# A four-layer graph network: the 17-tap convolution by even and odd places for two graphs at a time, with other work moved between engines

**Profiler page.** One profiled execution on the slowest core, in us unless ns is written; L12 is line 12 of the kernel. 1 busy time (PEld: TensorE's weight loads), 2 busy tenths in 40 slices (PEclk: granted clock), 3 DMA queues, 4 the chain that ended last, 5 costly groups with the idle time before them and its releaser, 6 DMA issues.

```text
span 135.5 us, 3106 instructions; the slowest of 8 cores (133.8 to 135.5 us)
## 1 busy us (share of the span) xinstructions
PE 119.2 (88%) x1044; PEld 104.0 (77%) x1044; DVE 99.0 (73%) x376; ACT 89.1 (66%) x199; POOL 61.8 (46%) x126
## 2 busy tenths in 40 slices
PE   6959799894598698999999999999999999999830
PEld 6849678673367376679987999969999999999620
DVE  0299899999747999998423997204996668778982
ACT  3039999999967875997777486685344355353550
POOL 7600646799999959179400077000024020203451
PEclk9999999999999999999999999999999999999997
DMA  3999963202000000000000000000000000000022
GB/s 73 208 302 320 327 244 99 77 7 77 0 2 0 5 2 0 0 5 0 0 0 5 0 0 0 0 5 0 10 0 0 0 0 0 5 0 0 0 80 77
DMA packets 3759, 6.54 MB, mean 48 GB/s; under 512 B 416, under 2 KB 2592, under 8 KB 3616
## 3 DMA queue, kind: packets, MB, share of 16 engines
q1 hardware_dynamic: 3312, 5.96, 14.1%
q10 hardware_dynamic: 432, 0.39, 1.3%
HBM read 5.83 MB, written 0.52 MB: 47 GB/s over the span
## 4 chain that ended last, share of the span: by engine, by line
PE 58%; DVE 18%; POOL 15%; issue 6%; ACT 1%; POOLq 0%; DVEq 0%
POOL area L778 8%; PE bank_F L368 6%; PE bank_F L374 5%; PE bank_F L369 5%; POOL w_lo L736 5%; DVE area L919 4%; PE bank_H L491 3%; DVE x L877 2%; PE bank_B L288 2%; PE bank_A L369 2%; PE bank_A L368 2%; PE bank_A L374 2%; DVE stat L860 2%; PE bank_E L402 2%; PE bank_A L359 2%
## 5 line engine op out<-in xcount | busy, mean ns | idle before, releaser
L778 POOL TENSOR_SCALAR area<-area,small 128x256 f32<-128x256 f32 x48 | 24.1, 517 | 14.8 <-DVE small L935 13.1
L790 POOL TENSOR_TENSOR stat<-stat,mhalf 128x2 f32<-128x2 f32 (+2 forms) x18 | 14.0, 777 | 34.6 <-DVE stat L867 17.8
L556 ACT ACTIVATE area<-area,he 128x256 f32<-128x256 f32 x64 | 26.9, 502 | 2.3 <-DVE small L919 2.3
L368 PE MATMUL bank_F<-h_hi,w_lo 128*128 128x256 f32 x51 | 13.5, 299 | 0.0
L369 PE MATMUL bank_F<-h_hi,w_hi 128*128 128x256 f32 x51 | 12.6, 282 | 0.0
L877 DVE TENSOR_SCALAR x<-area,stat 128x128 f32<-128x128 f32 x16 | 8.5, 573 | 2.9 <-POOL stat L790 2.9
L736 POOL TENSOR_TENSOR w_lo<-w_raw,w_hi 128x256 fp32r<-128x256 f32 x13 | 9.9, 788 | 0.0
L368 PEld LDWEIGHTS bank_F<-h_hi,w_lo 128*128 128x128 f32 x51 | 9.7, 189 | 0.1
L369 PEld LDWEIGHTS bank_F<-h_hi,w_hi 128*128 128x128 f32 x51 | 9.7, 190 | 0.1
L374 PE MATMUL bank_F<-h_lo,w_hi 128*128 128x256 f32 x51 | 7.7, 294 | 0.0
L374 PEld LDWEIGHTS bank_F<-h_lo,w_hi 128*128 128x128 f32 x51 | 6.6, 189 | 0.1
(11 more groups left out here) (393 smaller groups left out, 387.1 us busy)
## 6 DMA issues: line engine op xcount, KB each, us to landing
w_raw<-in_consts SPq DMA_DIRECT2D x1, 1664.0 KB, 13.2
adjT<-in_adjT SPq DMA_DIRECT2D x4, 256.0 KB, 2.6
adj<-in_adj SPq DMA_DIRECT2D x3, 256.0 KB, 7.1
cst<-in_consts SPq DMA_DIRECT2D x1, 697.0 KB, 9.2
x<-in_x SPq DMA_DIRECT2D x4, 128.0 KB, 9.1
out<-area SPq DMA_DIRECT2D x3, 128.0 KB, 1.8
xT<-in_xT ACTq DMA_DIRECT2D x2, 128.0 KB, 4.5
adj<-in_adj SPq DMA_DIRECT2D x2, 128.0 KB, 5.1
```

The lines of the kernel that those rows point to most:

```text
L368: pe.matmul(dst, w_lo[:, column:column + P], hi, start=first, stop=False, skip_group_check=True)
L556: last = act.activation(low[g][:, hp, t, h, :], sc[g][:, hp, t, h, :], ACT.Prelu, bias=he[g][:, t, at:at + 1], alpha=SLOPE)
L778: last = gp.tensor_scalar(low[g][:, hp, t, h, :], low[g][:, hp, t, h, :], 1.0, small[a][g][:, 2, at:at + 1], ALU.mult, ALU.add)
L790: last = gp.tensor_tensor(rstd, var, mhalf[:, 0:kinds * n].rearrange("p (k t) -> p k t", k=kinds), ALU.pow)
```

**Old kernel.**

- time, median of 3: 137.47 us (137.26 to 137.59)
- profiled execution: 137.29 us, span 135.5 us on the slowest core (133.8 to 135.5)
- PE / PE weight loads busy: 119.2 us (88%) / 104.0 us (77%)
- DVE busy: 99.0 us (73%)
- ACT busy: 89.1 us (66%)
- POOL busy: 61.8 us (46%)
- chain that ended last: PE 58%, DVE 18%, POOL 15%, issue 6%, ACT 1%
- granted TensorE clock: 0.964 to 0.994 of full speed, by core

**Reference program.**

```python
x = layernorm(x + L0(x, adj)); x = layernorm(x + L1(x, adj))      # two attention layers, 4 heads
x = layernorm(x + L2(x, adj)); x = layernorm(x + L3(x, adj))

def L2(x, mask, ...):
    xc = transpose(x)                                      # features by nodes
    h = relu(bn1(conv1d(xc, conv1_w, 0)))                  # one tap
    h = bn2(conv1d(h, conv2_w, 8))                         # 17 taps over 256 places, 128 to 128 features
    x_conv = transpose(relu(h + xc))
    s = x @ w_se.T + b_se                                  # 3 numbers a node
    sq = sum(s * s)
    dist = sq[:, :, None] + sq[:, None, :] - 2.0 * einsum('bnd,bmd->bnm', s, s)
    msg = relu(x @ w_msg.T + b_msg)
    x_nmp = einsum('bnm,bmd->bnd', exp(-dist) * mask, msg)
    gi = concatenate([x_conv, x_nmp]) @ w_ih.T + b_ih; gh = x @ w_hh.T + b_hh
    r = sigmoid(gi_r + gh_r); z = sigmoid(gi_z + gh_z); nn_ = tanh(gi_n + r * gh_n)
    return (1.0 - z) * nn_ + z * x

def L3(x, adj, ...):
    h = layer_norm(x, gamma, beta)
    return x + relu(adj @ h @ W_rel + b_rel + h @ W_root)
```

**Modification.** The 17-tap filter is computed for two graphs at a time from three half-rate streams: the odd places under the sum of the even and odd taps (9 products), and the two differences of even and odd places under the even taps (9) and the odd taps (8). Each product covers the 128 half-rate places of both graphs, so it has 256 moving columns again. The sums of taps and their high and low parts are new work for GpSimd and ScalarE, the differences for VectorE, and the streams are added on VectorE (`scale_odd`, `scale_conv`). The 3 numbers a node for the distances come as 3 more columns of the message product, GpSimd builds 21 factors a node from them, TensorE turns these over, and the distances take one fp32r product a tile. The relation bias takes one product a graph instead of two. In layer 0 TensorE subtracts the maxima of all four graphs, no longer GpSimd for graphs 2 and 3. All five lists of stages are in a new order: the second attention layer of all graphs now stands mostly ahead of the convolutions. The diff, with most of the lists left out:

```diff
...
+FOLDS = TAPS // 2
+SE = 3
+MS = P + SE
+TERMS = 7 * SE
...
-SUBTRACT = [["pe", "pe", "pool", "pool"],
+SUBTRACT = [["pe", "pe", "pe", "pe"],
             ["pool", "pool", "pool", "pool"]]
...
-        ones_row = sb("ones_row", [1, P], F32R)
-        brel_hi, brel_lo = sb("brel_hi", [1, NT * P], F32R), sb("brel_lo", [1, NT * P], F32R)
+        row_select = sb("row_select", [33, P])
+        ones_rows = sb("ones_rows", [33, P], F32R)
+        brel = sb("brel_parts", [33, NT * P], F32R)
         mhalf = sb("mhalf", [P, 2 * NT])
+        b_ext = sb("b_ext", [P, MS])
...
-        se = per_graph("se", [96, 2, N])
-        seL, seR = [t[:, 0, :] for t in se], [t[:, 1, :] for t in se]
-        x_parts, h1_parts = halves("x2T", N), halves("h1", N + 2 * PAD)
-        xconv_parts, xnmp_parts = halves("xconv", N), halves("xnmp", N)
+        factors = per_graph("factors", [P, NT, 2, TERMS], F32R)
+        factorsT = per_graph("factorsT", [TERMS, 2 * N], F32R)
+        x_parts, xnmp_parts = halves("x2T", N), halves("xnmp", N)
+        STREAMS = ("odd", "even", "next")
+        HS = N // 2
+        SW = HS + PAD
+        stream_parts = [[sb(f"stream_{half}_{q}", [P, len(STREAMS), 2, SW], F32R) for half in ("hi", "lo")]
+                        for q in range(B // 2)]
+        xconv_parts = [[half[:, 1 + g % 2, :, :].rearrange("p n i -> p (n i)")[:, 0:N] for half in stream_parts[g // 2]]
+                       for g in range(B)]
+        sum_hi, sum_lo = sb("sum_hi", [P, FOLDS * P], F32R), sb("sum_lo", [P, FOLDS * P], F32R)
+        folds = w_raw[:, 0:2 * FOLDS * P].rearrange("p (j two d) -> p j two d", two=2, d=P)
+        sums = folds[:, :, 1, :]
...
-        h1 = in_area(HALF + 3 * N, N + 2 * PAD)
-        msg = tiled(in_area(HALF + 5 * N, N))
+        h1 = in_area(HALF + 3 * N, N + 2 * PAD + 2)
+        by_parity = [v.rearrange("p (i two) -> p i two", two=2) for v in h1]
+        h1_odd = [v[:, 0:SW, 1] for v in by_parity]
+        h1_even = [[v[:, k:k + SW, 0] for k in range(2)] for v in by_parity]
+        parity_gap = [v.rearrange("p (k i) -> p k i", k=2) for v in in_area(5 * N, 2 * SW)]
+        msg = [v.rearrange("p (t d) -> p t d", t=NT) for v in in_area(HALF + 4 * N + 2 * PAD + 2, NT * (MS + SE))]
...
-            def places(g, name):
+            def message(g, name):
                 pe.wait_ge(sem("l2_xT"), g + 1)
                 if g == 0:
                     pe.wait_ge(sem("consts"), 16)
-                dst = claim(name, "s", "l2_se", g)
-                pe.matmul(dst[0:96, 0:N], c("wse"), x2T[g], start=True, stop=True).then_inc(sem("l2_s_full"), 1)
...
+            def turn_factors(g, name):
+                pe.wait_ge(sem("l2_factors"), g + 1)
+                dst = claim(name, "factors", "l2_factorsT", g)
+                for side in range(2):
+                    for t in range(NT):
+                        mm = pe.transpose(dst[0:TERMS, side * N + t * P:side * N + (t + 1) * P],
+                                          factors[g][:, t, side, :].bitcast(F32), ident)
+                mm.then_inc(sem("l2_factors_turned"), 1)
             def distances(g, name):
-                pe.wait_ge(sem("l2_se"), g + 1)
+                pe.wait_ge(sem("l2_factorsT"), g + 1)
                 dst = claim(name, "dist", "l2_near", g)
                 for t in range(NT):
-                    mm = pe.matmul(dst[:, t * N:(t + 1) * N], seL[g][:, t * P:(t + 1) * P], seR[g],
+                    mm = pe.matmul(dst[:, t * N:(t + 1) * N], factorsT[g][:, t * P:(t + 1) * P], factorsT[g][:, N:2 * N],
                                    start=True, stop=True)
                 mm.then_inc(sem("l2_dist_full"), 1)
...
+            def stream_passes(which, j0, j1, q):
+                s = STREAMS.index(which)
+                dst = place["conv2" if s else "conv2_odd", 2 * q + 1, None][:, (s == 2) * N:(s == 2) * N + N]
+                for j in range(j0, j1):
+                    hi, lo = (stream_parts[q][half][:, s, :, j:j + HS] for half in range(2))
+                    if s == 0 and j < FOLDS:
+                        w = (sum_hi[:, j * P:(j + 1) * P], sum_lo[:, j * P:(j + 1) * P])
+                    else:
+                        k = 2 * j + (s == 2)
+                        w = (w_hi[:, k * P:(k + 1) * P], w_lo[:, k * P:(k + 1) * P])
+                    yield dst, w, hi, lo, j
+            def fir_high(which, j0, j1, q, name=None):
+                if j0 == 0 and which == "odd":
+                    if q == 0:
+                        pe.wait_ge(sem("sum_lo"), 1)
+                    pe.wait_ge(sem("l2_odd_hi"), 2 * q + 2)
+                    claim(name, "conv2_odd", "l2_odd", 2 * q + 1)
+                elif j0 == 0 and which == "even":
+                    pe.wait_ge(sem("l2_gap_hi"), 2 * q + 2)
+                    claim(name, "conv2", "l2_conv", 2 * q + 1)
+                for dst, (w_high, w_low), hi, lo, j in stream_passes(which, j0, j1, q):
+                    pe.matmul(dst, w_low, hi, start=(j == 0), stop=False, skip_group_check=True)
+                    pe.matmul(dst, w_high, hi, start=False, stop=False, skip_group_check=True)
+            def fir_low(which, q):
+                if which == "odd":
+                    pe.wait_ge(sem("l2_h1_lo"), 2 * q + 2)
+                last_fold = FOLDS - (which == "next")
+                for dst, (w_high, w_low), hi, lo, j in stream_passes(which, 0, last_fold + 1, q):
+                    mm = pe.matmul(dst, w_high, lo, start=False, stop=(j == last_fold), skip_group_check=True)
+                if which == "odd":
+                    mm.then_inc(sem("l2_odd_full"), 1)
...
-                pe.matmul(dst[:, 0:NT * P], ones_row[:], brel_hi[:], start=True, stop=False, skip_group_check=True)
-                pe.matmul(dst[:, 0:NT * P], ones_row[:], brel_lo[:], start=False, stop=False, skip_group_check=True)
+                pe.matmul(dst[:, 0:NT * P], ones_rows[:], brel[:], start=True, stop=False, skip_group_check=True)
...
-            places(0, name="E"); state_new(0, name="B"); taps_high(0, 4, 0, name="F"); taps_high(4, 8, 0)
-            turn_scores(1, 2, 2, name="B"); taps_high(8, 13, 0); distances(0, name="E")
-            turn_scores(1, 3, 2, name="B"); turn_scores(1, 0, 2, name="A"); taps_high(13, 17, 0); turn_x2(1, name="B")
-            turn_x1(3, name="A"); taps_low(0, 9, 0); project(1, 3, name="A"); turn_scores(1, 1, 2, name="B")
...
+            aggregate(1, 3, name="B"); conv1(1, name="C"); turn_factors(0, name="B"); message(1, name="C")
+            fir_high('odd', 0, 5, 0, name="E"); state_new(1, name="C"); turn_x2(2, name="D"); fir_high('odd', 5, 9, 0)
+            fir_high('even', 0, 5, 0, name="B"); message(2, name="D"); conv1(2, name="C"); fir_high('even', 5, 9, 0)
+            distances(0, name="C"); back01(1, 3, name="D"); fir_low('odd', 0); turn_factors(1, name="C")
+            fir_low('even', 0); turn_factors(2, name="C"); fir_high('next', 0, 4, 0); distances(1, name="C")
+            state_new(2, name="D"); fir_high('next', 4, 8, 0); gather(0, name="D"); gather(1, name="E")
+            turn_x2(3, name="C"); fir_low('next', 0); gate_early(0, 0, name="E"); gate_early(2, 0, name="C")
...
+            fir_high('odd', 0, 5, 1, name="B"); back2(0, name="D"); gate_early(2, 1, name="C"); gate_high(2, 1)
+            gate_low(1, 1); gate_low(2, 1); fir_high('odd', 5, 9, 1); fir_high('even', 0, 5, 1, name="E")
+            message(3, name="C"); fir_high('even', 5, 9, 1); back2(1, name="C"); fir_low('odd', 1)
+            distances(2, name="D"); fir_low('even', 1); turn_factors(3, name="D"); fir_high('next', 0, 4, 1)
+            fir_high('next', 4, 8, 1); gather(2, name="C"); fir_low('next', 1); distances(3, name="D")
...
+            def round_odd(g):
                 act.wait_ge(sem("l2_h1"), g + 1)
-                act.activation(h1_parts[g][0][:], h1[g], ACT.Copy).then_inc(sem("l2_h1_hi"), 1)
+                act.activation(stream_parts[g // 2][0][:, 0, g % 2, :], h1_odd[g], ACT.Copy).then_inc(sem("l2_odd_hi"), 1)
+            def round_differences(g):
+                act.wait_ge(sem("l2_gap"), g + 1)
+                act.activation(stream_parts[g // 2][0][:, 1:3, g % 2, :], parity_gap[g], ACT.Copy)\
+                    .then_inc(sem("l2_gap_hi"), 1)
...
-            def distance_rows(g):
-                act.wait_ge(sem("l2_s_full"), g + 1)
-                act.wait_ge(sem("se_margin"), g + 1)
-                s = place["s", g, None][:, 0:N]
-                act.activation(se[g][0:3, :, :], s[0:3, :].unsqueeze(1).broadcast_to([3, 2, N]), ACT.Identity,
-                               bias=c("bse")[0:3, :])
-                act.activation(seL[g][32:35, :], s[32:35, :], ACT.Square, bias=c("bse")[32:35, :])
-                act.activation(seR[g][64:67, :], s[64:67, :], ACT.Square, bias=c("bse")[64:67, :])\
-                    .then_inc(sem("l2_se"), 1)
+            def copy_factors(g):
+                act.wait_ge(sem("l2_factors_turned"), g + 1)
```

(158 more changed lines are left out.)

149 lines of the change are left out of this document (54 added, 95 removed).

**Estimate beforehand.** TensorE was taken to bound the kernel where the convolution runs, with slack before 54 us. From 137.5 us, 8.3 us saved and 4 us charged gave 133.2 us, range 129.5 to 137.5.

**Effect.** Run time went down by 1.3%.

The kernel takes 136.12 us (median of 4, 135.53 to 137.84) where the kernel before takes 137.53 us on the same chip: a ratio of 0.9874, 95% interval 0.9844 to 0.9905, so 1.3% faster. The forecast was 133.2 us. The profiled execution's span is 134.1 us on the slowest core (132.2 to 134.1).

A forecast was written before the change was run, and what follows sets the result against it.

The forecast's parts named there:

- 8.3 us of TensorE's work saved: In the convolution stretch: 5.8 us from 48 fewer products plus 2.5 us from cheaper distances.
- charge of 4 us: Given back: attention with less convolution work to fill TensorE's waits, extra VectorE work, graphs 2 and 3 ending together; 4 us.
- no loss: GpSimd, full from 26 to 42 us, loses 8.3 us of shifts and gains 6.3 us of tap-sum passes.
- the saturated stretch: From 70 to 119 us, where the convolution runs and TensorE is busy for 48.9 of 49 us.
- work removed from it there comes off the end: TensorE work removed from 70 to 119 us shortens the kernel; 48 fewer convolution products were sized at 5.8 us.
- each early stretch: Three early stretches, in each of which DVE and ACT were said to carry 10.8 to 14.7 us.
- The rival forecast of 139.5 us: Attention bound by DVE and ACT, TensorE idling 9 us or more there; about 139.5 us; chance of slower 0.13.
- The subtraction: In layer 0, graphs 2 and 3: 32 more TensorE products, 3.5 us, but early, where TensorE has slack.
- The distances: One fp32r pass of two products, about 0.24 us a graph in place of 0.86; 2.5 us off in all.

**Why the prediction was wrong in size.**

The forecast was 133.2 us, a gain of 4.3 us from 8.3 us of TensorE's work saved less a charge of 4 us; the kernel gained 1.4 us. Three steps failed, and the last two of them nearly cancelled.

- **Main cause of the shortfall: GpSimd's passes over the tap sums.** The prediction had weighed 8.3 us of shifts taken from GpSimd against 6.3 us of passes and called it no loss. With the tap sums left out the kernel took 133.66 us in place of 136.12, 2.5 us less, of the 2.9 us by which the kernel after missed the forecast. GpSimd itself was hardly on the chain (2% of it). VectorE, which the chain of waits follows from 23 to 55 us, is slowed by the passes: beside them an addition of 128x256 took 0.98 us in place of 0.425, and two scalings of 128x128 took 0.83 and 0.76 in place of 0.34, and two operations of 128x8 took 0.60 and 0.67 in place of 0.17. The passes also moved what stands behind them: a further addition took 1.24 us beside two other GpSimd operations, and 0.46 us without the sums. In that stretch VectorE's additions and scalings took 2.2 us less without the sums, and each later point of the kernel came 2.3 to 2.4 us earlier. ScalarE's rounding (1.06 us) and the later start of the shifts behind the sums went away in the same run; neither is on the chain there, but they were not tried by themselves.
- The Trainium skill, SBUF — State Buffer, section "SBUF: two separate sides", says that VectorE and GpSimd share a pair of ports as an exclusive lock, which a VectorE operation with two SBUF inputs or in a two-port mode needs. The traces agree, with GpSimd's one-input shifts as with its two-input passes. In the kernel before an addition of 128x256 that started with 0.16 us of a shift to run took 0.43 us, with 0.31 us to run 0.58, with 0.41 us to run 0.68. With 0.46 us of a pass over the weights to run it took 0.74, and in the kernel after with 0.70 us of a pass over the sums to run 0.98. That is each time the 0.425 us of the addition alone plus what GpSimd still had to run less 0.15 us. Where it started within 0.05 us after a shift began, the addition took 0.425 us and the shift 0.73, where most shifts take 0.47 to 0.48.
- The kernel before had shown the price. On its slowest core one scaling of 128x128 took 2.77 us, beside a bias addition and three passes over the weights of GpSimd, and stood so in the chain of waits (start, length, what; two scalings together):

```profile
44.65 2.95 DVE x L877 x2
```

- **Products taken from the saturated stretch do not come off one for one.** The prediction's step "work removed from it there comes off the end" was wrong, and it was the largest term. The count was right: 48 products fewer, 6.0 us of TensorE's slots. But with 48 products left out of the kernel before the time fell by 1.3 us (to 136.42), not 5.8, and with 48 more left out of the kernel after by 2.1 us (to 133.91). TensorE was busy for 48.9 of 49 us there, and yet GpSimd's shifts, ScalarE's copies and VectorE stood just behind: the waiting of TensorE rose by 3.7 us in the first case.
- **The charge of 4 us for the new order was wrong the other way.** The old order, with 48 products fewer and the subtraction on TensorE, takes 135.49 us; the kernel after without its tap sums takes 133.66. So the new order, together with the cheaper distances, came out about 2 us faster than that and not slower. That a charge of 4 us nearly covered what the products did not bring was luck, not reasoning. It had named VectorE and ScalarE, priced them by estimate, and read 10.8 to 14.7 us for both in each early stretch, where ScalarE has 8.5 of 12 us from 42 to 54 us. The rival forecast of 139.5 us had the place right, as VectorE does set the time of the early attention stages, but TensorE's waiting up to the last gate product rose by only 0.8 us.
- **The subtraction was forecast right.** It was to fall into slack: 32 more products on TensorE made the kernel before 1.0 us faster (136.69 us), while GpSimd lost 16 shifts and its share of the chain that ended last went from 15% to 0%. Leaving them out of the kernel after changed it by 0.3 us, within the intervals.
- **The distances were mis-sized.** Two products of 21 rows take 0.43 us a graph, not 0.24: 1.6 us of slots were saved, not 2.5. As with the convolution products, only a part of such a saving can be expected in the time; it was not measured by itself.
- **The tail.** Graph 2 ends with graph 3 now, and VectorE has its moments, norm and doubled output to do after the last gate product: 15.9 us from there to the end in place of 15.1 (medians over the cores). In the chain of waits of the kernel after (start, length, what), six scalings of graphs 2 and 3 stand in a row:

```profile
124.47 1.91 DVE area L959 x6
```

- **What the 1.3% are made of.** The old order with 48 products fewer and the subtraction on TensorE, without tap sums, factors and a new order, takes 135.49 us, 2.2 us under the kernel before at 137.69. The kernel after has that much less convolution work, a new order and cheaper distances, pays 2.5 us for the tap sums and 0.8 us in the tail, and ends at 136.12. What the new order is worth without the cheaper distances was not measured.

**What to carry to other kernels.**

An engine that is 99% busy in a kernel with tuned lists is not thereby the only limit: leave out as many of its instructions as the change would save, in the old order, and time that before building the change (here 1.3 us of 5.8). Price a helper pass on GpSimd by what VectorE does on the chain beside it, not by GpSimd's own time (here 2.5 us for 5.8 us of passes, although GpSimd had 8.3 us of shifts less); if its result is needed late, as these sums were (first used at 75.7 us, made at 38 to 45), look for a place where VectorE's SBUF operations are off the chain. When two items are paired to save work, count the tail, as both then end together.

**What the runs showed of the hardware.**

- A VectorE addition of 128x256 with both inputs in SBUF, 0.425 us alone, waited out the GpSimd operation in progress, less 0.15 us, in both kernels, whether that was a shift with one input (0.43 to 0.68 us in all in the kernel before) or a pass with two (0.74 us there, 0.98 us in the kernel after). Where it started within 0.05 us after a shift began, the shift took 0.73 us in place of 0.47 to 0.48, and the addition its 0.425. The addition could wait for more than one: 1.24 us beside the end of a shift and a bias addition, 1.02 us where 0.05 us of one pass was left and the next one followed. A scaling of 128x128, 0.34 us alone, took 0.52 to 0.61 us beside shifts, up to 0.83 us beside passes with two inputs, and 2.77 us once, beside four such operations in a row. The running maxima, which take one of their inputs from PSUM, kept their 0.41 us in the same stretch.
- A pair of products with 21 rows between products with 128 rows takes 0.21 us for each, at the full granted clock, where one of 128 rows among its like takes 0.12. In the records the weights of the first 21-row product are loaded only as that product starts, 0.20 us after the product before it had started, and the same happens at the next change back to 128 rows. The rows and the loads were not varied apart, so the reason is argued from two places of the trace.
